# Graph attention: read-out with columns on partitions, column sums as a 65th value column, and half of the key copies on VectorE

### Which function is being tuned?

```python
energy = einsum('bnc,bcm->bnm', x_q, x_k)
attention = softmax(energy, axis=-1)
attention = attention / (1e-07 + attention.sum(axis=1, keepdims=True))
x_r = einsum('bcn,bnm->bcm', x_v, attention)
x_r = relu(einsum('oc,bcn->bon', w_t, x - x_r) + b_t[None, :, None])
return x + x_r
```

### Which lines change?

The attention is now the weights and the values are moved, so that the read-out has 128 of the 256 columns m on partitions, in two halves. The reciprocal row sums stand as a 65th column beside the 64 values of each group, so one matmul gives the values and the column sums; VectorE then takes the reciprocal of 4 numbers per partition, scales, and TensorE transposes the scaled read-out back (turn_back). The order of the stages on TensorE and VectorE is changed. The keys' second half is written by VectorE instead of ScalarE.

```diff
--- before.py
+++ after.py
@@ -213,15 +213,16 @@
         w0, bv, bt = sb("w0", 3, P), sb("bv", P), sb("bt", 1)
         qk = sb("qk", 2, 2, D)
         att = sb("att", 2, 4, D)
-        neg_max, row_sum, row_inv = sb("neg_max", NP, 4), sb("row_sum", NP, 4), sb("row_inv", NP, 4)
-        xv_b, xv_n = sb("xv_b", 2, D), sb("xv_n", 2, D)
-        col_inv, diff, gate = sb("col_inv", 2, D), sb("diff", 2, D), sb("gate", 2, D)
+        neg_max, row_sum = sb("neg_max", NP, 4), sb("row_sum", NP, 4)
+        xv_b, xv_n = sb("xv_b", 2, D), sb("xv_n", 2, 4, S + 1)
+        col_inv, xr_t = sb("col_inv", 2, 4), sb("xr_t", 2, D)
+        diff, gate = sb("diff", 2, D), sb("gate", 2, D)
 
         ld_w, out_free = sem("ld_w"), sem("out_free")
         ld_xy = [sem(f"ld_xy{p}") for p in range(NP)]
         proj_ps, qk_ok, xv_ps, xvb_ok, xvn_ok = sem("proj_ps"), sem("qk_ok"), sem("xv_ps"), sem("xvb_ok"), sem("xvn_ok")
         en_ps, max_ok, exp_ok, inv_ok = sem("en_ps"), sem("max_ok"), sem("exp_ok"), sem("inv_ok")
-        xr_ps, xrn_ok, diff_ok = sem("xr_ps"), sem("xrn_ok"), sem("diff_ok")
+        xr_ps, xrn_ok, back_ps, diff_ok = sem("xr_ps"), sem("xrn_ok"), sem("back_ps"), sem("diff_ok")
         t_ps, gate_ok, keep_ok, out_ok = sem("t_ps"), sem("gate_ok"), sem("keep_ok"), sem("out_ok")
 
         x_rows = io["x"].rearrange("(t q) d -> t q d", q=P)
@@ -365,16 +366,22 @@
                 pe.wait_ge(exp_ok, t + 1)
                 pe.wait_ge(xvn_ok, t + 1)
                 after(pe, xrn_ok, 3 * t)
-                for b in range(2):
-                    for j in range(2):
-                        pe.matmul(ps[b * S:(b + 1) * S, XR, 0:D], xv_n[:, p % 2, (2 * b + j) * S:(2 * b + j + 1) * S],
-                                  att[:, p % 2, 2 * b + j, :], start=(j == 0), stop=(j == 1))
-                for b in range(2):
-                    for j in range(2):
-                        mm = pe.matmul(ps[b * S:(b + 1) * S, XR, D:2 * D],
-                                       row_inv[:, p, 2 * b + j:2 * b + j + 1].broadcast_to([P, S]),
-                                       att[:, p % 2, 2 * b + j, :], start=(j == 0), stop=(j == 1))
+                for half in range(2):
+                    for b in range(2):
+                        out = slice((2 * half + b) * (S + 1), (2 * half + b + 1) * (S + 1))
+                        for j in range(2):
+                            mm = pe.matmul(ps[:, XR, out], att[:, p % 2, 2 * b + j, half * P:(half + 1) * P], xv_n[:, p % 2, 2 * b + j, :],
+                                           start=(j == 0), stop=(j == 1))
                 mm.then_inc(xr_ps, 1)
+
+            def turn_back(t, p):
+
+                pe.wait_ge(ld_b, 16 * N_B_CONST)
+                pe.wait_ge(xrn_ok, 3 * t + 3)
+                after(pe, gate_ok, t)
+                for half in range(2):
+                    mm = pe.transpose(ps[:, TPS, D + half * P:D + (half + 1) * P], xr_t[:, p % 2, half * P:(half + 1) * P], w["ident"][:, :])
+                mm.then_inc(back_ps, 1)
 
             def mix_out(t, p):
                 pe.wait_ge(diff_ok, t + 1)
@@ -416,7 +423,7 @@
                 if t == TILES - 2:
                     keys_in()
 
-            run(pe, ((3, project), (2, energy), (1, read_out), (0, mix_out)), closing)
+            run(pe, ((2, energy), (3, project), (0, turn_back), (1, read_out), (0, mix_out)), closing)
 
         @block.scalar
         def _(act):
@@ -458,12 +465,11 @@
 
             def keys_in():
                 act.wait_ge(ld_b, 16 * N_B_CONST)
-                for c in range(2):
-                    act.wait_ge(entry["k_ps"], c + 1)
-                    for m in range(NM):
-                        op = act.activation(w["self_k"][:, c, :, m, :], ps[:, OPEN[c], :].rearrange("f (b k) -> f b k", k=S), ACT.Identity,
-                                            bias=layer_vec("bk", NM * c + m), scale=w["lane"][:, m:m + 1])
-                    op.then_inc(entry["k_ok"], 1)
+                act.wait_ge(entry["k_ps"], 1)
+                for m in range(NM):
+                    op = act.activation(w["self_k"][:, 0, :, m, :], ps[:, OPEN[0], :].rearrange("f (b k) -> f b k", k=S), ACT.Identity,
+                                        bias=layer_vec("bk", m), scale=w["lane"][:, m:m + 1])
+                op.then_inc(entry["k_ok"], 1)
 
             def closing(t):
                 if t == TILES - 4:
@@ -496,30 +502,33 @@
             def scale_values(t, p):
 
                 dve.wait_ge(exp_ok, t + 1)
-                dve.reciprocal(row_inv[:, p, :], row_sum[:, p, :]).then_inc(inv_ok, 1)
+                after(dve, xr_ps, t - 1)
+                inv = xv_n[:, p % 2, :, S]
+                dve.reciprocal(inv, row_sum[:, p, :]).then_inc(inv_ok, 1)
                 dve.wait_ge(inv_ok, t + 1)
                 dve.wait_ge(xvb_ok, t + 1)
-                after(dve, xr_ps, t - 1)
-                dve.tensor_tensor(xv_n[:, p % 2, :].rearrange("q (b j c) -> q b j c", b=2, j=2),
+                dve.tensor_tensor(xv_n[:, p % 2, :, 0:S].rearrange("q (b j) c -> q b j c", b=2),
                                   xv_b[:, p % 2, :].rearrange("q (j b c) -> q b j c", b=2, j=2),
-                                  row_inv[:, p, :].rearrange("q (b j) -> q b j", b=2).unsqueeze(3).broadcast_to([P, 2, 2, S]),
+                                  inv.rearrange("q (b j) -> q b j", b=2).unsqueeze(3).broadcast_to([P, 2, 2, S]),
                                   ALU.mult).then_inc(xvn_ok, 1)
 
             def normalize(t, p):
 
                 dve.wait_ge(xr_ps, t + 1)
-                dve.tensor_scalar(col_inv[:, p % 2, :], ps[:, XR, D:2 * D], 1e-7, None, ALU.add).then_inc(xrn_ok, 1)
+                sums = ps[:, XR, 0:4 * (S + 1)].rearrange("m (g c) -> m g c", c=S + 1)
+                dve.tensor_scalar(col_inv[:, p % 2, :], sums[:, :, S], 1e-7, None, ALU.add).then_inc(xrn_ok, 1)
                 dve.wait_ge(xrn_ok, 3 * t + 1)
                 dve.reciprocal(col_inv[:, p % 2, :], col_inv[:, p % 2, :]).then_inc(xrn_ok, 1)
                 dve.wait_ge(xrn_ok, 3 * t + 2)
-                after(dve, t_ps, t - 1)
-                dve.tensor_tensor(diff[:, p % 2, :], ps[:, XR, 0:D], col_inv[:, p % 2, :], ALU.mult).then_inc(xrn_ok, 1)
+                after(dve, back_ps, t - 1)
+                dve.tensor_tensor(xr_t[:, p % 2, :].rearrange("m (g c) -> m g c", g=4), sums[:, :, 0:S],
+                                  col_inv[:, p % 2, :].unsqueeze(2).broadcast_to([P, 4, S]), ALU.mult).then_inc(xrn_ok, 1)
 
             def difference(t, p):
 
-                dve.wait_ge(xrn_ok, 3 * t + 3)
+                dve.wait_ge(back_ps, t + 1)
                 dve.wait_ge(keep_ok, t + 1)
-                dve.tensor_tensor(diff[:, p % 2, :], x_keep[:, p, :], diff[:, p % 2, :], ALU.subtract).then_inc(diff_ok, 1)
+                dve.tensor_tensor(diff[:, p % 2, :], x_keep[:, p, :], ps[:, TPS, D:2 * D], ALU.subtract).then_inc(diff_ok, 1)
 
             def stats_in():
                 dve.memset(w["minus_half"][:, :], -0.5).then_inc(entry["half_ok"], 1)
@@ -534,6 +543,15 @@
                     dve.wait_ge(entry["stat_ok"], NP + p + 1)
                     dve.tensor_scalar(var_in[:, p:p + 1], mv_in[:, p, 1:2], EPS, None, ALU.add).then_inc(entry["var_ok"], 1)
 
+            def keys_in():
+                dve.wait_ge(ld_b, 16 * N_B_CONST)
+                dve.wait_ge(ld_set["first"], 16 * SETS["first"])
+                dve.wait_ge(entry["k_ps"], 2)
+                for m in range(NM):
+                    op = dve.tensor_scalar(w["self_k"][:, 1, :, m, :], ps[:, OPEN[1], :].rearrange("f (b k) -> f b k", k=S), w["lane"][:, m:m + 1],
+                                           layer_vec("bk", NM + m), ALU.mult, ALU.add)
+                op.then_inc(entry["k_ok"], 1)
+
             def norm_in():
                 dve.wait_ge(entry["rstd_ok"], 1)
                 for p in range(NP):
@@ -545,8 +563,10 @@
                     stats_in()
                 if t == TILES - 5:
                     norm_in()
-
-            run(dve, ((3, values), (2, row_max), (1, normalize), (2, scale_values), (1, difference)), closing)
+                if t == TILES - 1:
+                    keys_in()
+
+            run(dve, ((2, row_max), (0, difference), (3, values), (1, normalize), (2, scale_values)), closing)
 
 
 def phase_b(nc, io, ps, w, x_mid, ld_b, ld_c, ld_set, zero_ok, a_stored, b_loads, entry, stored, c_loads, head):
```

### What did one profiled run look like?

The page is one execution under the profiler, slowest core; times in us unless marked ns, Lnnn a source line. Parts: engine busy times, 40 slices in busy tenths (PEclk is TensorE's granted clock), DMA queues, the critical chain, the costliest instruction groups (busy, mean ns, idle before and its releaser), DMA issues. The chain is left out here.

```text
span 1252.2 us, 21156 instructions
## 1 busy us (share of the span) xinstructions
PE 1112.4 (89%) x7808; PEld 694.3 (55%) x7808; DVE 861.2 (69%) x1605; ACT 541.8 (43%) x1004; POOL 424.9 (34%) x387
## 2 busy tenths in 40 slices
PE   6977878899999999999999999888988988989966
PEld 4654556558658657658667667564442432523414
DVE  4875776776866865866866866854467696595664
ACT  3535344464473463474474473441304314314221
POOL 2111343343332442342343343332235254164240
PEclk9998888999999999999999999989998997999988
DMA  7120100000102002102100000120010010000100
GB/s 235 59 93 18 44 1 18 22 2 20 36 0 67 21 0 76 34 0 70 51 14 19 21 17 17 53 79 17 1 34 20 1 38 16 6 30 1 34 0 17
DMA packets 37375, 40.73 MB, mean 33 GB/s; under 512 B 8064, under 2 KB 32832, under 8 KB 37072
## 3 DMA queue, kind: packets, MB, share of 16 engines
q1 hardware_dynamic: 37200, 40.01, 10.0%
q0 software_dynamic: 128, 0.10, 0.1%
HBM read 31.71 MB, written 8.39 MB: 32 GB/s over the span
## 5 line engine op out<-in xcount | busy, mean ns | idle before, releaser
L1329 DVE TENSOR_REDUCE b_neg_max<-head_area 128x16 f32<-128x1024 f32 x64 | 77.9, 1217 | 87.2 <-POOL head_area L764 86.7
L2034 POOL TENSOR_TENSOR c_rs<-c_st,head_area 128x512 f32<-128x512 f32 x64 | 82.2, 1286 | 129.9 <-DVE c_st L2442 129.9
L769 POOL TENSOR_TENSOR b_rstd<-b_var,minus_half 128x1 f32<-128x1 f32 x63 | 34.5, 548 | 256.8 <-DVE b_var L1358 256.8
L1012 PE MATMUL ps<-b_hT_mlp,wl 128*128 128x512 f32 x224 | 108.8, 608 | 8.4 <-ACT b_hT_mlp L1145 7.2
L1180 ACT ACTIVATE head_area<-head_area 128x1024 f32<-128x1024 f32 x64 | 68.0, 1062 | 103.3 <-DVE head_area L1334 102.7
L1026 PE MATMUL ps<-w,b_act_g 128*128 128x256 f32 x448 | 105.7, 390 | 2.7 <-ACT b_act_g L1198 2.7
L764 POOL TENSOR_TENSOR head_area<-head_area,b_self_add 128x1024 f32<-128x1024 f32 x32 | 75.7, 2365 | 81.0 <-DVE head_area L1322 81.0
L764 POOL TENSOR_TENSOR head_area<-head_area,b_cross_add 128x1024 f32<-128x1024 f32 x32 | 75.4, 2358 | 80.6 <-DVE head_area L1322 80.6
L1185 ACT ACTIVATE head_area<-ps 128x512 f32<-128x512 f32 x128 | 70.2, 606 | 63.4 <-PE ps L960 63.4
L1026 PEld LDWEIGHTS ps<-w,b_act_g 128*128 128x128 f32 x448 | 85.0, 195 | 18.4 <-issue 4.6
L845 PE MATMUL ps<-head_area,wl 128*128 128x512 f32 x176 | 85.0, 606 | 2.0 <-SPq L661 2.0
(11 more groups left out here) (251 smaller groups left out, 2336.9 us busy)
## 6 DMA issues: line engine op xcount, KB each, us to landing
b_x_in<-x_mid SPq DMA_DIRECT2D x9, 512.0 KB, 3.9
wl<-in_wl SPq DMA_DIRECT2D x4, 1024.0 KB, 6.7
head_area<-in_ctxT SPq DMA_DIRECT2D x8, 512.0 KB, 3.8
x_mid<-b_x_out SPq DMA_DIRECT2D x8, 512.0 KB, 2.9
area<-in_wc SPq DMA_DIRECT2D x1, 2336.0 KB, 8.3
a_x_in<-in_x SPq DMA_DIRECT2D x16, 128.0 KB, 2.8
a_y_in<-in_ctx SPq DMA_DIRECT2D x16, 128.0 KB, 3.4
w<-in_w SPq DMA_DIRECT2D x2, 1024.0 KB, 9.5
```

The lines of the kernel that those rows point to most:

```text
L1012: mm = pe.matmul(ps[:, YB + j % 2, :], weight("w1", k, j * P, (j + 1) * P), hT_mlp[:, k, :], start=(k == 0), stop=(k == NC - 1))
L1329: dve.tensor_reduce(neg_max[:, k % 2, :], t, AX, ALU.max, negate=True).then_inc(max_ok, 1)
L2034: pool.tensor_tensor(rs[:, i % 4, :], st[:, i % 3, :], rF[:, i // RS, :], ALU.mult).then_inc(rs_ok, 1)
```

### What were the times without the change?

| | us |
|---|---|
| median of three runs | 1250.8 |
| lowest, highest | 1249.71, 1253.63 |
| the profiled execution's own time | 1254.03 |
| its span in the profile | 1252.2 |

### Did it help?

Run time went down by 1.3%.

The changed kernel takes 1233.4 us (median; 1231.73 to 1234.46), the kernel before 1250.26 us beside it: a ratio of 0.9866, with a 95% interval of 0.9845 to 0.9887. That is 16.9 us faster.

What follows compares the result with a forecast made beforehand. The prediction took TensorE and VectorE as nearly equally loaded in graph attention, with TensorE waiting for VectorE at the read-out. Its terms, 6.4 - 9.5 - 1 - 1.5, gave about -5.6 us: 1245 us, range 1238 to 1250.

Steps and rivals of the forecast that it cites:

- The direction and the mechanism: Graph-attention loop: VectorE's 1.753 us reciprocal delays TensorE's read-out, 10.3 us of waits; chance of over 0.3% faster 0.66.
- the price on TensorE: Graph-attention tiles: new read-out and two transposes cost TensorE 0.4 us more a tile, 6.4 us over sixteen.
- The order: Graph-attention stage: energy ahead of projection covers part of the 5.3 us wait for loads, gaining 1 us.
- VectorE's relief: Read-out in graph attention: the shorter reciprocal removes most of TensorE's 10.3 us of waits, counted as 9.5 us gained.
- The key copies: End of the graph-attention stage: ScalarE's eight copies, 5.5 us, split over two engines, gaining 1.5 us.
- The other side of the range: Graph-attention loop: TensorE sole limit at 0.6 us more a tile, 9.6 us, half the waits staying: 1253 us; no separate chance.

### Why the prediction missed

**Main cause of the outcome.** The kernel became 16.9 us faster, and 14.3 us of that is in the graph attention. The main cause is the new read-out's relief of VectorE: it is what shortens the tile loop. With the new read-out alone a tile took 4.96 us instead of 5.48, the attention stage ended 8.2 us earlier and the kernel took 1241.1 us, 0.9932 of the kernel before beside it. With nothing but the reciprocal cut from 256 columns to 4 in the old kernel, a tile took 4.92 us and the stage ended 8.0 us earlier. The same gain with and without the new work on TensorE shows both that the reciprocal was the brake and that TensorE paid nothing that shows for its removal. The new order of the stages (energy ahead of projection, the row maximum ahead of the values) added 3.8 us on top of the new read-out, and moving half of the key copies to VectorE another 2.3 us.

How the gain divides between read-out and order depends on which is counted first. The order alone, in the old kernel, left the loop at 5.49 us a tile but ended the stage 7.1 us earlier (about 2 us of it the pace at the start), and the read-out on top of it gave 5.0 us (118.58 to 113.62 us). The times do not rank the two: the kernel with the order alone took 0.9926 of the kernel before, the one with the read-out alone 0.9932. All these steps are taken from one profile each, and TensorE's pace moves them by up to about 2 us.

**The direction and the mechanism were right.** The prediction said that VectorE's 1.753 us reciprocal made TensorE wait 10.3 us at the read-out, and that these waits would go. They went from 10.3 to 0.0 us; with the new read-out alone 1.5 us were left, and the new order took those.

**The term that failed: the price on TensorE.** The prediction took 0.4 us more a tile, 6.4 us in all, for a read-out with weights of 128x128, from four passes that took 0.54 us. Measured, sixteen such passes took 1.74 us, 0.109 us each, and the two transposes 0.21 us; against the old 1.92 us that is 0.03 us a tile more, and 0.04 us by the tile loops with and without it (4.96 and 4.92 us). The four passes that were taken as the pace were no slower: their starts lie 0.109 to 0.112 us apart, though they move 128 columns each and not 65, but the next instruction, the energy, starts 0.205 us after the last of them, and the 0.54 us held this change from one kind to the next. In the changed kernel, where the transposes follow, the same four take 60.92 - 60.47 = 0.45 us. In place of 6.4 us the price was some 0.6 us (by the changed kernel's tile of 5.01 us, 0.09 us more than TensorE's 4.92, it is 1.4 us with the new order). With 0.6 us the forecast of 5.6 us becomes 11.4 us, about 1239 us, and would still have missed the measured 1233.4 us; of the rest some 2.8 us are the order's, and 2.6 us lie outside the stage. The Trainium skill, page "TensorE: Matmul & The Clock Gate", section "LDWEIGHTS (loading the stationary operand)", puts a weight load at its columns divided by 1.2 in ns, an estimate of 107 ns for 128 columns; the trace's 109 ns a pass agrees, and that sentence would have given 1.7 us for the read-out.

**The order was counted too small.** The prediction gave it 1 us, for hiding part of the wait for loads. That part was sized right: the wait fell from 5.3 to 4.6 us in total, and the stretch around it by 1.25 us. What was missed are two other waits that only the order takes away. One stands ahead of the first read-out: 1.25 to 1.49 us in the old order, with the old read-out and with the new one alike, and none in the new order; the prediction had booked it to VectorE's relief. The other is the wait for loads that faster tiles run into: with the new read-out in the old order it was 7.09 us in two places, with the new order 4.21 us. For the new read-out alone that is 1.49 + 2.88 = 4.4 us, and the stage became 3.8 us shorter by the order. That figure is not firm: with the split key copies in both kernels the order moved the stage's end by 3.1 us, all of it ahead of the first read-out and some 2 us of it the pace there. In the measured times the same step is about 8 us without the split copies (0.9932 to 0.9866) and about 3 us with them (0.9890 to 0.9866), each known to some 4 us. Whether TensorE's or VectorE's part of the order does it was not tried.

**The start was partly chance.** The first read-out starts at 15.64 us in the changed kernel's profile and at 19.23 us in the old one's. About 2 us of that are passes that ran at half the pace in the one profile (until 15.1 us) and at full pace in the other. It does not come from the order: with the new read-out, the new order and the old key copies the passes also ran at half the pace until about 15.2 us, and the first read-out started at 17.81 us.

**The key copies** were put at 1.5 us and are worth 1.94 us from the second keys' matmuls to the end of the stage.

**The parts overlap.** The order by itself, in the old kernel, was worth 7.1 us (about 2 us of it the pace at the start), the read-out by itself 8.2 us, and both together 12.0 us, not 15.3. Part of this is waits that both remove: of TensorE's 10.3 us at the read-out the order alone leaves 5.9 us, the read-out alone 1.5 us and both together none, so some 2.9 us go with either. This sharing is read from the profiles and was not tested by itself.

**What limited the gain.** Where the order stayed old, faster tiles ran into the wait for loads: it grew from 4.94 us before (5.24 us in a second profile) to 5.62 us with the short reciprocal and to 6.20 us with the new read-out alone. In the changed kernel the 3.88 us that are left are followed by a granted clock of 0.51 (windows; length, busy us of PE, PEld, DVE, ACT and POOL, granted clock, DMA share, GB/s):

```profile
68.00:81.00 13.00, 12.54 (x47) 10.35 (x48) 5.08 (x22) 4.07 (x14) 0.72 (x1) 0.51 0.17 57
81.00:93.00 12.00, 12.00 (x92) 10.34 (x90) 8.88 (x23) 6.97 (x26) 2.85 (x3) 1.00 0.07 23
```

**The other side of the range.** The prediction's way to a slower kernel was TensorE as the sole limit, at 0.6 us more a tile. TensorE did become the sole limit: the loop has no waits in its middle. But its tile takes 5.01 us, 0.09 us more than its own work before (4.92 us with the reciprocal cut short), and not 0.6 us more.

**Outside the stage.** The two profiles differ by another 5.4 us in the last stage, where no code differs, for the granted clock was 0.66 in the kernel before and 1.00 after; profiled a second time, the kernel before did not have it, and its stage ended at 125.39 us as in the first. No row that the prediction used could have told of it.

### What carries over to other kernels?

Before pricing new matmuls by a neighbour's pace, take the pace from the starts inside a run of the same kind, not up to the next kind of instruction: the price of four passes between others was 24% too high here (0.135 against 0.109 us), and over sixteen tiles the price on TensorE was half of the error. A long operation on VectorE whose values are the same on many partitions (here 256 reciprocals, repeated on 64 partitions) becomes nearly free (178 ns in place of 1753) if the matmul that makes them puts the long axis on partitions. When two edits remove the same wait, their worths do not add: 7.1 and 8.2 us by themselves gave 12.0 us together. When a loop gets faster, ask where its loads are released: here two edits that made each tile 0.5 us shorter lengthened the wait for loads, until the order of the stages moved work in front of it.

### What did the runs show of the hardware?

Passes with 128x128 weights and 65 moved columns follow each other every 0.109 us, about as fast as the old ones with half as many weight columns and 256 moved columns (0.120 us). With 128x128 weights, passes of 65 and of 128 moved columns start 0.11 us apart alike; only with 256 moved columns it is more, 0.215 us (65.70 to 66.13 us for two in the kernel before).

After the wait for loads ahead of tile 12 TensorE runs at half the pace in every profile, and how long differs: the passes were back at full pace 4.6 us after the wait with the new order alone (72.98 to 77.6 us), but 12.3 us after it in the changed kernel (68.46 to 80.74 us), although TensorE did not pause there. It differs between two executions of one program too: in the kernel before the read-out behind the wait ran at full pace in the first profile (1.09 us, 4.2 us behind the start of the projection) and mostly at half in the second (1.73 us, 4.9 us behind it). In the changed kernel two tiles took 5.9 us longer for it (63.45 to 83.28 us is 19.83 us; less the wait of 3.88 us and two tiles of 5.01 us). The granted clock over that stretch, 68 to 81 us, is 0.51, so almost all of it ran at the lower of the two levels, 1.2 GHz. The Trainium skill, page "TensorE: Matmul & The Clock Gate", Part 1, says that the clock falls to half when TensorE has idled and is released by work; the granted clock of 0.51 behind the wait agrees. What keeps the clock low for that long was not tried.

At the very start passes run at half the pace too, but the profile's granted clock reads 1.00 there. In the kernel before (timeline, and then windows with the columns as above):

```profile
10.41 1.19 PE L345 MATMUL ps<-a_y_in,a_w 128*128 128x256 f32 x2 [1.27 <-ACT a_qk L428]
...
13.24 1.93 PE L359 MATMUL ps<-a_qk 64*128 64x256 f32 x8
```

```profile
12.00:15.00 3.00, 3.00 (x14) 2.11 (x12) 0.42 (x1) 0.60 (x1) 0.00 (x0) 1.00 1.01 371
```

The changed kernel, whose energy takes 1.14 us at 10.16 us, and then the same kernel with all key copies on ScalarE, which differs from it only in the key copies behind 100 us:

```profile
10.16 1.14 PE L360 MATMUL ps<-a_qk 64*128 64x256 f32 x8 [1.18 <-ACT a_qk L435]
...
15.64 1.97 PE L373 MATMUL ps<-a_xv_n,a_att 128*128 128x65 f32 x16
```

```profile
10.45 2.08 PE L360 MATMUL ps<-a_qk 64*128 64x256 f32 x8 [1.18 <-ACT a_qk L435]
...
17.81 1.97 PE L373 MATMUL ps<-a_xv_n,a_att 128*128 128x65 f32 x16
```

The first read-out is 2.2 us later in the second of them. The trace's clock records begin only at 14.9 us in the kernel before, at 9.1 us in the changed kernel and at 14.8 us in the third, and the column reads 1.00 where there is none. So a clock column of 1.00 in the first microseconds does not say that the passes ran at full pace; their durations do.
